# Mamba block on eight cores: weight conversions in smaller pieces, B's diagonals moved from VectorE to GpSimd, the mean's square read from PSUM

## The chip, the cores and the metric

The kernel runs on the eight cores of one Trainium2 chip. Every core computes one of eight sequences (2048 tokens of 1024 features) through the whole network; the cores share weights in HBM, but exchange nothing. The metric is the device time in microseconds of the slowest core. The kernel before takes 2987.8 us (median of three runs, 2981.83 to 2992.01).

## What is computed

A layer with a state-space (Mamba) block, then a feed-forward block, an attention block and the feed-forward block again. The change touches only the first part:

```python
x = x + mamba(_layernorm(x), ...)          # this part
x = x + _L0_ffn_ref(_layernorm(x), ...)
x = x + _L0_attn_b_ref(_layernorm(x), ...)
x = x + _L0_ffn_ref(_layernorm(x), ...)

# mamba
xb, zb = jnp.split(x @ in_proj_w, 2, axis=-1)      # 2 x 2048 channels
xb = silu(causal_conv(xb, conv_w) + conv_b)
zb = silu(zb)
A = -jnp.exp(A_log)
x_dbl = xb @ x_proj_w                              # dt (128), B (16), C (16)
dt = softplus(dt @ dt_proj_w + dt_proj_b)
decay = jnp.exp(dt[..., None] * A)
inp = dt[..., None] * Bm[:, :, None, :] * xb[..., None]
h = decay * h + inp                                # over the tokens, 16 states
y = sum_n(h * C) + xb * D
out = y * zb @ out_proj_w
```

The layer norm needs, for each token, the mean and the variance (mean of the squares less the square of the mean).

## The kernel before

**Tiling.** Features lie on the 128 partitions, tokens on the free axis. The 2048 tokens are four quarters (q) of 512, the 2048 inner channels 16 groups (c) of 128. One step s = 16 q + c computes one group of one quarter; there are 64 steps. A step has 8 pairs (p), two of the 16 states each; P = 8 s + p counts all 512 pairs. Two pairs make a double pair J = P // 2, of which there are 256.

**The chain of a pair.** TensorE multiplies the transposed v = dt * xb with B's diagonals and so spreads B over the tokens (`inp`, 8 matmuls, line 1164). ScalarE makes the two decays (`decay`, line 1350). VectorE runs the two scans (`scan`, line 1495), 512 elements each, reading a decay from SBUF and the input from PSUM. For each double pair GpSimd saves the last column (line 966) and multiplies the states with C (`hc`, line 971, 2048 elements). TensorE adds the four products into y (`sum_y`, line 1188). After four double pairs VectorE multiplies y with silu(z) (`gate`, line 1505). GpSimd also makes v for the next step once a step (line 956), after ScalarE's softplus (line 1334).

**What sets the order.** Nothing is scheduled at run time: `MambaPlan.walk` writes, for every pair, three lists of side work (in projection `z` and `xa`, convolution `xc`, x projection `xp`, out projection `o0`/`o8`, the statistics `st` and `ap` of the next quarter's norm), and each engine walks the pairs in order, its own instructions in program order, with semaphores between engines. `inp(P + 1)` stands ahead of pair P's other work on TensorE; behind it, at even P, stands `sum_y` of the double pair (P - 4) / 2, and behind that the side work. `inp` of pair P waits until scan P - 2 has emptied its PSUM banks. Four buffers hold the states, so the scans may be up to four double pairs ahead of GpSimd.

**B's diagonals.** At s = 16 q - 2, p = 5, thus in pairs 117, 245 and 373, the 16 rows of B for the next quarter are transposed (`b_transpose`, line 1117). `b_diagonals` on VectorE copies them to the tile bt (line 1460) and multiplies an identity with them, both read as broadcasts, to give the tile dg of 4096 elements a partition (line 1467). Quarter 0 does this once before the first scan. dg has two buffers. The new diagonals are first read by `inp(16 * 8 * q)`, 11 pairs later.

**The mean's square.** At the end of a quarter's statistics ScalarE copies the mean from its PSUM bank ("sta") to the SBUF tile mean (line 1258). `variance` on VectorE then multiplies the tile mean with itself (line 1396) and subtracts that from the bank of the squares ("stb", line 1399). `freed` says which semaphore lets the next user of a bank go on: for "sta" the copy, for "stb" the subtraction. This happens six times: before the first step and at the end of steps 1, 16, 32, 55 and 59 (`STATS`). In the last five TensorE's next two jobs are the in projection z of that step, in the bank "sta", and dt of a later step (line 1143), in the bank "stb".

**Weight conversions.** The weights come as float32. GpSimd issues DMAs that convert them to bfloat16 from one HBM tensor to another: the second half of in_proj (`ip_pk` to `ip_bf`) in four DMAs of 512 rows (`cast_in`), the out projection (`op_pk` to `op_bf`) in two DMAs of 512 rows (`cast_out`), at (s, p) = (0, 5), (1, 5), (2, 5) and (4, 1), (5, 1); the first `cast_in` goes out in the first stage. From step 7 on one DMA a step, at p = 1, converts the feed-forward weights. SyncE's queue loads the converted blocks of 128 rows as they are needed (`load_wi` for `ip_bf`, `ld_wo` for `op_bf`, `load_xs` for slices of x); a load waits on the semaphore of its conversion.

Of the kernel before, what the change touches and what calls it, by code (L numbers as in the profile page):

```python
# [10 lines left out]
ALU = mybir.AluOpType  # L11
# [10 lines left out]
NQ = T // TQ  # L22
# [36 lines left out]

    "gp_wi", "gp_v", "gp_cy", "gp_hc",  # L60

# [235 lines left out]
class MambaPlan:  # L297
# [6 lines left out]
    def __init__(self):  # L304
        self.side = {(P, i): [] for P in range(NPAIR) for i in range(3)}
        self.intro, self.outro = [], []
        self.bank, self.before = {}, {}
        self.ip, self.xs, self.xs_before = {}, {}, {}
        self.now = self.intro
        self.held = [False] * 8  # L310
        self.taken = [0] * 8
        self.holder = [None] * 8
        self.banks = 8
        self.turn = 0
        self.silus, self.adds = [], []
        self.slot = 0
        self.ring = {"wi": [0, [True] * 3], "wo": [0, [True] * 2],
                     "cd": [0, [True] * 2], "xs": [0, [True] * 4]}
        self.xs_at = [None] * 4
        self.stores, self.store_at = [0] * 4, {}  # L320
        self.begun = set()
        self.z_done = set()
        self.walk()
# [98 lines left out]
    def work(self, it):  # L422
# [31 lines left out]
        elif kind == "xp":  # L454
# [6 lines left out]
            if hi == 16:  # L461
                self.drop(("xp", q, half))
        elif kind == "bt":
            self.take(it)
            self.now.append(it)
# [136 lines left out]
    def freed(self, name):  # L602
# [4 lines left out]
        if kind == "sta":  # L607
            return "act_mean", n + 1
        if kind == "stb":
# [159 lines left out]
def sp_mamba(sp, C, M):  # L769
    d = C.dram  # L770

    def side(items):
        for it in items:
# [13 lines left out]
            elif kind == "ld_wo":  # L787
                q, m = it[1:]
                n = 8 * q + m
                sp.wait_ge("pe_out", n - 1)  # L790
                sp.wait_ge(f"m_o{m // 4}", 16)
                sp.dma(f"m_wo{n % 2}", flat(C.wo[n % 2]),
# [37 lines left out]
    def load_wi(it):  # L830
# [21 lines left out]
        else:  # L852
            sp.wait_ge(f"m_c{m // 4}", 16)
        sp.dma(f"m_wi{n % 3}", flat(C.wi[n % 3]),
# [78 lines left out]
def gp_mamba(gp, C, M):  # L933
    d, S = C.dram, C.sem

    def side(items):
        for it in items:
            if it[0] == "ld_wi" and M.ip[it[1:]] < 16:
# [8 lines left out]
                if n == 12:  # L947
                    cast_in(4)
            elif it[0] == "v":
                v(it[1])  # L950

    def v(s):
# [22 lines left out]

    def cast_in(b):
        gp.dma(f"m_c{b}", d["ip_bf"][b * 512:(b + 1) * 512, :],
               d["ip_pk"][b * 512:(b + 1) * 512, :])

    def cast_out(b):  # L980
        gp.dma(f"m_o{b}", d["op_bf"][b * 512:(b + 1) * 512, :],
               d["op_pk"][b * 512:(b + 1) * 512, :])

# [16 lines left out]
    gp.dma("m_mask", d["offmc"], d["offm"])  # L1000
    casts = {(0, 5): 5, (1, 5): 6, (2, 5): 7}
    for P in range(NPAIR):
        q, s, c, p = head(P)
        if (s, p) in casts:
            cast_in(casts[s, p])
        elif p == 1 and s in (4, 5):
            cast_out(s - 4)
        elif p == 1 and 7 <= s < 39:
# [3 lines left out]
        if p % 2 == 1:  # L1012
            hc(P // 2)
        for i in range(3):
            side(M.side[P, i])
# [3 lines left out]
def pe_mamba(pe, C, M):  # L1019
# [137 lines left out]
    def inp(P):  # L1157
        q, s, c, p = head(P)
        pe.wait_ge("act_vT", s + 1)
        pe.wait_ge("ve_dg", q + 1)  # L1160
        pe.wait_ge("ve_scan", P - 1)
# [210 lines left out]
def ve_mamba(ve, C, M):  # L1372
# [20 lines left out]
    def variance(q):  # L1393
        mean, r = C.mean[q > NQ], C.rstd[q > NQ]
        ve.wait_ge("act_mean", q + 1)
        ve.e.tensor_tensor(out=r, in0=mean, in1=mean,
                           op=ALU.mult).then_inc(S["ve_var"], 1)
# [60 lines left out]
    def b_diagonals(q):  # L1458
        ve.wait_ge("pe_bt", q + 1)
        ve.e.tensor_copy(  # L1460
            out=C.bt.rearrange("p g (t n) -> p t g n", t=4),
            in_=C.work(M.bank["bt", q]).bitcast(BF16)[:, 0:64]
            .rearrange("p (t g n) -> p t g n", t=4, n=2)
        ).then_inc(S["ve_bt"], 1)
        ve.wait_ge("ve_bt", q + 1)
        ve.wait_ge("pe_inp", 128 * (q - 1))
        ve.e.tensor_tensor(
            out=C.dg[q % 2].rearrange("p g (c n) -> p g c n", n=2),
            in0=C.id64.unsqueeze(1).unsqueeze(3)
# [992 lines left out]
```

## Time and profile before

| | us |
|---|---|
| median of three runs, slowest core | 2987.8 |
| the profiled execution's own time | 2982.72 |
| its slowest core's span (core 4) | 2980.8 |
| spans of the eight cores | 2955.4 to 2980.8 |
| busy, TensorE matmuls | 2429.1 (81%) |
| busy, VectorE | 1876.8 (63%) |
| busy, ScalarE | 1788.5 (60%) |
| busy, GpSimd | 1382.3 (46%) |

The profile is one execution. A busy share is an average over stages: the 64 steps lie from about 127 us to about 1560 us, the feed-forward and attention blocks behind them. Lines name the engine, the source line and output<-input; AR and X are the two big SBUF tensors, ps is PSUM, SPq is SyncE's DMA queue. A number in square brackets is the idle time of the engine ahead of the row, with what released it.

### The profile page before, as it was taken

The numbers are of one execution on the slowest core, as the hardware profiler recorded it, in microseconds if no ns is written. First come the engines' busy times: TensorE is split into PE (matmuls) and PEld (weight loads), VectorE is DVE, ScalarE is ACT, GpSimd is POOL, SyncE is SP. The second block draws the span as 40 slices with busy tenths as digits, with TensorE's granted clock in tenths as the row PEclk, the third lists the DMA queues.
The fourth block names the chain that finished last, engine by engine and source line by source line (L and its number), as shares of the span: only waits on it lengthen the run. The fifth ranks groups of instructions, "written<-read, shape, count | busy, mean of one in ns | idle before, by whom it ended". The sixth has DMA issues, their size and how long they took to land.

```text
span 2980.8 us, 48150 instructions; the slowest of 8 cores (2955.4 to 2980.8 us)
## 1 busy us (share of the span) xinstructions
PE 2429.1 (81%) x16340; PEld 1134.7 (38%) x16340; DVE 1876.8 (63%) x1903; ACT 1788.5 (60%) x2520; POOL 1382.3 (46%) x716
## 2 busy tenths in 40 slices
PE   6655887788877887776667999899878887999999
PEld 2222332233322333332223444344556663444444
DVE  3476999899989999999984643420367673301001
ACT  3465997689876887778762643653243433644643
POOL 2455997689976998888771100100171134100000
PEclk8767998899988999898878999999999997999999
DMA  6645333453344455230115676132101122222234
GB/s 187 155 102 87 82 90 100 119 131 89 71 113 132 109 110 116 65 125 14 47 58 194 187 228 180 57 126 76 39 16 37 30 57 66 64 77 76 78 92 145
DMA packets 129422, 292.35 MB, mean 98 GB/s; under 512 B 16576, under 2 KB 25216, under 8 KB 126736
## 3 DMA queue, kind: packets, MB, share of 16 engines
q1 hardware_dynamic: 125152, 254.37, 28.3%
q0 software_dynamic: 4032, 34.90, 7.6%
q8 instruction: 138, 2.26, 0.3%
q14 instruction: 100, 0.82, 0.1%
HBM read 295.74 MB, written 57.90 MB: 119 GB/s over the span
## 4 chain that ended last, share of the span: by engine, by line
PE 53%; DVE 16%; ACT 14%; issue 11%; DMA 4%; SPq 0%; DVEq 0%; POOL 0%; ACTq 0%; POOLq 0%
PE ps L1998 15%; PE ps L2015 15%; DVE X L1495 11%; ACT AR L1350 8%; PE ps L2077 5%; PE ps L1080 4%; PE ps L1188 3%; PE ps L1164 2%; PE ps L2149 2%; ACT L1350 1%; PE ps L1065 1%; DMA AR<-ip_bf 1%; ACT L1334 1%; DVE AR L1505 1%; PE ps L1094 1%
## 5 line engine op out<-in xcount | busy, mean ns | idle before, releaser
L1495 DVE TENSOR_TENSOR_SCAN X<-AR,ps 128x512 bf16<-128x512 f32 x1024 | 1201.0, 1243 | 80.8 <-PE ps L1164 69.1
L971 POOL TENSOR_TENSOR AR<-X 128x2048 bf16<-128x2048 bf16 x256 | 1040.4, 4064 | 56.4 <-DVE X L1495 56.3
L1350 ACT ACTIVATE AR<-AR 128x512 f32<-128x512 f32 x1024 | 652.4, 711 | 17.1 <-DVE X L1495 16.3
L1998 PE MATMUL ps<-AR 128*128 128x512 bf16 x2048 | 458.1, 387 | 9.1 <-ACT AR L1859 9.1
L1164 PE MATMUL ps<-AR 64*128 64x128 bf16 x4096 | 216.5, 229 | 289.1 <-DVE X L1495 275.5
L2015 PE MATMUL ps<-AR 128*128 128x512 bf16 x2048 | 444.3, 380 | 6.0 <-ACT AR L1859 6.0
L1960 DVE TENSOR_TENSOR X<-AR,X 128x512 f32<-128x512 f32 x64 | 43.4, 692 | 515.6 <-ACT AR L1900 515.2
L1859 ACT ACTIVATE AR<-AR 128x1024 bf16<-128x1024 bf16 x256 | 258.9, 1047 | 145.6 <-DMA AR<-w1c 79.0
L1080 PE MATMUL ps<-X,AR 128*128 128x512 bf16 x1024 | 279.5, 421 | 49.1 <-DMA AR<-ip_bf 23.3
L1188 PE MATMUL ps<-AR 128*128 128x512 bf16 x1024 | 306.8, 428 | 5.7 <-POOL AR L971 5.7
L1164 PEld LDWEIGHTS ps<-AR 64*128 64x128 bf16 x4096 | 131.1, 98 | 473.4 <-issue 473.2
L1998 PEld LDWEIGHTS ps<-AR 128*128 128x128 bf16 x2048 | 203.6, 100 | 265.6 <-issue 34.6
L1622 POOL TENSOR_TENSOR AR<-X 128x512 f32<-128x512 f32 x10 | 12.6, 1263 | 621.9 <-DVE X L1960 381.6
L2015 PEld LDWEIGHTS ps<-AR 128*128 128x128 bf16 x2048 | 200.7, 98 | 249.0 <-issue 8.6
L1882 ACT ACTIVATE AR<-ps,AR 128x1024 bf16<-128x1024 f32 x128 | 153.8, 1203 | 151.7 <-PE ps L1998 148.9
L2077 PE MATMUL ps<-AR 128*128 128x256 bf16 x1536 | 189.5, 285 | 28.6 <-DVE AR L2257 10.1
L1080 PEld LDWEIGHTS ps<-X,AR 128*128 128x128 bf16 x1024 | 104.6, 107 | 200.0 <-issue 111.0
L1900 ACT ACTIVATE AR<-ps,AR 128x512 f32<-128x512 f32 x64 | 46.2, 773 | 220.7 <-PE ps L2015 212.6
L2077 PEld LDWEIGHTS ps<-AR 128*128 128x128 bf16 x1536 | 153.1, 102 | 57.7 <-issue 33.1
L1341 ACT ACTIVATE AR<-ps 128x512 bf16<-128x512 bf16 x64 | 38.2, 597 | 182.9 <-PE ps L1151 182.9
L1188 PEld LDWEIGHTS ps<-AR 128*128 128x128 bf16 x1024 | 91.1, 105 | 125.9 <-issue 50.7
L1134 PE MATMUL ps<-AR 128*128 128x512 bf16 x512 | 124.5, 392 | 4.4 <-DMA AR<-op_bf 3.3
(142 smaller groups left out, 2494.7 us busy)
## 6 DMA issues: line engine op xcount, KB each, us to landing
AR<-w SPq DMA_DIRECT2D x64, 512.0 KB, 5.4
AR<-w1c SPq DMA_DIRECT2D x128, 256.0 KB, 2.7
AR<-w2c SPq DMA_DIRECT2D x128, 256.0 KB, 4.2
AR<-ip_bf SPq DMA_DIRECT2D x112, 256.0 KB, 4.1
AR<-x_fm SPq DMA_DIRECT2D x80, 256.0 KB, 4.9
AR<-op_bf SPq DMA_DIRECT2D x32, 512.0 KB, 5.1
AR<-cdg SPq DMA_DIRECT2D x48, 256.0 KB, 3.6
X<-ip_pk SPq DMA_DIRECT2D x16, 512.0 KB, 5.9
```

Of the source, the lines that this page charges most:

```text
L971: gp.e.tensor_tensor(out=flat(C.hc[J % 2]).rearrange("p (k e) -> p k e", k=2), in0=C.hh[J % 4], in1=C.cbc[q % 2][:, 2 * j:2 * j + 2, :], o ...
L1080: f = pe.e.matmul(b, C.wi[n % 3][:, k, :], C.xn[q % 2][k], start=(k == 0), stop=(k == 7))
L1134: f = pe.e.matmul(b, C.wo[n % 2][:, k, :], C.yz[(16 * q + k) % NYZ], start=(k == 0), stop=(k == 15))
L1164: f = pe.e.matmul(C.bank(2 * (P % 2) + h)[:, tb * 128:tb * 128 + 128], C.vT[s % 2][64 * h:64 * h + 64, tb * 128:tb * 128 + 128], C.dg[q % ...
L1188: f = pe.e.matmul(C.py, C.ident[:], C.hc[J % 2][:, n, :], start=False, stop=(j == 3 and n == 3))
L1350: act.e.activation(out=C.dec[P % 4][:, n, :], in_=C.dtt[s % 2], func=AF.Exp, scale=C.av[:, c, 2 * p + n:2 * p + n + 1]).then_inc(S["act_ex ...
L1495: f = ve.e.tensor_tensor_scan(out=C.hh[J % 4][:, P % 2, n * TQ:(n + 1) * TQ], data0=C.dec[P % 4][:, n, :], data1=b[:, :, n], initial=0.0 i ...
L1859: act.e.sign(out=w, in_=w).then_inc(S["act_sign"], 1)
L1882: act.e.activation(out=C.hact[:, m, :], in_=C.pair(2 * ((40 * (hx % 2) + m) % 3)), func=AF.Gelu, scale=C.al1_t[:, m:m + 1], bias=C.b1_t[:, ...
L1998: i = pe.e.matmul(pairs[m][:, ch * 512:ch * 512 + 512], C.wu[n % NW][:, k, :], xn[ch][:, k, :], start=(k == 0), stop=(k == 7))
L2015: i = pe.e.matmul(b[:, ch * 512:ch * 512 + 512], C.wu[n % NW][:, k, :], C.hact[:, kk, ch * 512:ch * 512 + 512], start=(kk == 0), stop=(kk ...
L2077: f = pe.e.matmul(b[:, 0:256], C.wts[i][:, j, k * 128:k * 128 + 128], C.xu(w)[:, k, :], start=(k == 0), stop=(k == 7))
```

## The change

Three edits. **Conversions:** the three `cast_in` of steps 0 to 2 become six of 256 rows at (0, 5), (1, 1), (1, 5), (2, 1), (2, 5), (3, 1); the two `cast_out` become eight of 128 rows at (3, 5), (4, 1), (4, 5), (5, 1), (5, 5), (6, 1), (6, 5), (7, 5). **Diagonals:** for quarters 1 to 3 VectorE only copies bt; GpSimd multiplies in four pieces of 1024 elements, each behind the `hc` at 2, 4, 6 and 8 pairs after the pair of `b_transpose`; `inp` waits for the piece that it reads. **Mean's square:** the first operand is read from the bank "sta", which is now free only when VectorE has read it.

```diff
@@ class MambaPlan
+        self.bt_at = {}
...
         elif kind == "bt":
+            self.bt_at[it[1]] = self.slot
             self.take(it)
...
         if kind == "sta":
-            return "act_mean", n + 1
+            return "ve_var", 2 * n + 1
@@ sp_mamba
-                sp.wait_ge(f"m_o{m // 4}", 16)
+                sp.wait_ge(f"m_o{m // 4}", 64)
...
-            sp.wait_ge(f"m_c{m // 4}", 16)
+            sp.wait_ge(f"m_c{m // 4}", 16 if m < 20 else 32)
@@ gp_mamba
+    def b_diagonals(q, r):
+
+        gp.wait_ge("ve_bt", q + 1)
+        gp.wait_ge("pe_inp", 128 * (q - 1))
+        gp.e.tensor_tensor(
+            out=C.dg[q % 2][:, 8 * r:8 * r + 8, :]
+            .rearrange("p g (c n) -> p g c n", n=2),
+            in0=C.id64.unsqueeze(1).unsqueeze(3)
+            .broadcast_to([128, 8, 64, 2]),
+            in1=C.bt.rearrange("p g (t n) -> p (g t) n", n=2)
+            [:, 8 * r:8 * r + 8, :].unsqueeze(2)
+            .broadcast_to([128, 8, 64, 2]),
+            op=ALU.mult).then_inc(S["gp_dg"], 1)
...
-    def cast_in(b):
-        gp.dma(f"m_c{b}", d["ip_bf"][b * 512:(b + 1) * 512, :],
-               d["ip_pk"][b * 512:(b + 1) * 512, :])
-
-    def cast_out(b):
-        gp.dma(f"m_o{b}", d["op_bf"][b * 512:(b + 1) * 512, :],
-               d["op_pk"][b * 512:(b + 1) * 512, :])
+    def cast_in(b, r, n):
+        gp.dma(f"m_c{b}", d["ip_bf"][b * 512 + r:b * 512 + r + n, :],
+               d["ip_pk"][b * 512 + r:b * 512 + r + n, :])
+
+    def cast_out(m):
+        gp.dma(f"m_o{m // 4}", d["op_bf"][m * 128:(m + 1) * 128, :],
+               d["op_pk"][m * 128:(m + 1) * 128, :])
...
-        if (s, p) in casts:
-            cast_in(casts[s, p])
-        elif p == 1 and s in (4, 5):
-            cast_out(s - 4)
+        i = 2 * s + (p == 5)
+        if p in (1, 5) and 1 <= i < 7:
+            cast_in(5 + (i - 1) // 2, (i - 1) % 2 * 256, 256)
+        elif p in (1, 5) and 7 <= i < 14:
+            cast_out(i - 7)
+        elif (s, p) == (7, 5):
+            cast_out(7)
         elif p == 1 and 7 <= s < 39:
             cast_ff(s - 7)
...
         if p % 2 == 1:
             hc(P // 2)
+            for n in range(1, NQ):
+                r = (P - M.bt_at[n] - 1) // 2
+                if 0 <= r < 4:
+                    b_diagonals(n, r)
@@ pe_mamba, inp
-        pe.wait_ge("ve_dg", q + 1)
+        if q == 0:
+            pe.wait_ge("ve_dg", 1)
+        else:
+            pe.wait_ge("gp_dg", 4 * (q - 1) + p // 2 + 1)
@@ ve_mamba
-        ve.e.tensor_tensor(out=r, in0=mean, in1=mean,
+        ve.e.tensor_tensor(out=r, in0=C.work(M.bank["sta", q]), in1=mean,
                            op=ALU.mult).then_inc(S["ve_var"], 1)
...
     def b_diagonals(q):
         ve.wait_ge("pe_bt", q + 1)
+        if q == 1:
+            ve.wait_ge("ve_dg", 1)
+        if q >= 2:
+            ve.wait_ge("gp_dg", 4 * (q - 1))
         ve.e.tensor_copy(
...
+        if q > 0:
+            return
```

GpSimd's program from the transposition of quarter 3 on. Before, one multiplication with C (128x2048) follows the other; line 956 is v, the DMA a conversion of an attention weight:

```order
L966 CAST AR<-X 128x4 [waits ve_scan,pe_sum]
L971 TENSOR_TENSOR AR<-X 128x2048
L956 TENSOR_TENSOR AR<-AR 128x512 [waits act_dt,act_xb,pe_vt]
L86 DMA woc<-wopk 32x16384
L966 CAST AR<-X 128x4 [waits ve_scan,pe_sum]
L971 TENSOR_TENSOR AR<-X 128x2048
```

After the change (line 987 is `hc`, 972 is v, 958 the new piece):

```order
L987 TENSOR_TENSOR AR<-X 128x2048
L958 TENSOR_TENSOR AR<-AR 128x1024 [waits ve_bt,pe_inp]
L972 TENSOR_TENSOR AR<-AR 128x512 [waits act_dt,act_xb,pe_vt]
L86 DMA woc<-wopk 32x16384
L982 CAST AR<-X 128x4 [waits ve_scan,pe_sum]
L987 TENSOR_TENSOR AR<-X 128x2048
L958 TENSOR_TENSOR AR<-AR 128x1024
L982 CAST AR<-X 128x4 [waits ve_scan,pe_sum]
L987 TENSOR_TENSOR AR<-X 128x2048
L958 TENSOR_TENSOR AR<-AR 128x1024
L982 CAST AR<-X 128x4 [waits ve_scan,pe_sum]
L987 TENSOR_TENSOR AR<-X 128x2048
```

Four pieces stand behind four successive `hc`, with one v among them; the next quarters' places look the same.

VectorE's program at the same place, before (1495 is a scan, ps0 and ps1 its inputs):

```order
L1495 SCALAR_TENSOR_TENSOR X<-AR,ps1 128x512 [waits act_exp]
L1460 COPY AR<-ps2 128x4x8x2 [waits pe_bt]
L1467 TENSOR_TENSOR AR<-AR 128x4096 [waits ve_bt]
L1495 SCALAR_TENSOR_TENSOR X<-AR,ps0 128x512 [waits pe_inp,gp_hc,act_exp]
```

and after the change:

```order
L1525 SCALAR_TENSOR_TENSOR X<-AR,ps1 128x512 [waits act_exp]
L1489 COPY AR<-ps2 128x4x8x2 [waits pe_bt,gp_dg]
L1525 SCALAR_TENSOR_TENSOR X<-AR,ps0 128x512 [waits pe_inp,gp_hc,act_exp]
```

The multiplication of 4096 elements is gone from between two scans; the copy stays.

GpSimd's conversions in step 3 and 4 after the change, where before there was one DMA of 64x16384 in step 4:

```order
L86 DMA op_bf<-op_pk 16x16384
L982 CAST AR<-X 128x4 [waits ve_scan,pe_sum]
L987 TENSOR_TENSOR AR<-X 128x2048
L982 CAST AR<-X 128x4 [waits ve_scan,pe_sum]
L987 TENSOR_TENSOR AR<-X 128x2048
L972 TENSOR_TENSOR AR<-AR 128x512 [waits act_dt,act_xb,pe_vt]
L86 DMA op_bf<-op_pk 16x16384
```

Two double pairs lie between two conversions.

## Rows read from the trace of the kernel before

**Rows 1.** Windows: us, busy PE, PEld, DVE, ACT, POOL; clock, DMA share, GB/s.
```profile
300.00:400.00 100.00, 83.40 (x656) 36.16 (x653) 99.27 (x97) 93.52 (x150) 94.23 (x51) 0.98 0.34 84
```
**Rows 2.** Waits of TensorE: us in total, times, longest.
```profile
PE ps L1080 <- DMA AR<-ip_bf: 23.3, 5, 19.8
```
**Rows 3.** Timeline of core 4, 262 to 300 us: start, us, engine, line.
```profile
266.12 0.54 POOL L86 DMA_DIRECT2D op_bf<-op_pk  x1
...
267.90 1.81 SPq L86 DMA_DIRECT2D AR<-ip_bf  x2
...
288.93 3.57 PE L1080 MATMUL ps<-X,AR 128*128 128x512 bf16 x8 [19.76 <-DMA AR<-ip_bf]
...
293.21 2.33 DVE L1495 TENSOR_TENSOR_SCAN X<-AR,ps 128x512 bf16<-128x512 f32 x2 [19.89 <-PE ps L1164]
```
**Rows 4.** Core 2: its span, and its scans at the same place.
```profile
core 2: 2966.3 us, clock 0.921
...
293.06 3.44 DVE L1495 TENSOR_TENSOR_SCAN X<-AR,ps 128x512 bf16<-128x512 f32 x3 [5.25 <-PE ps L1164]
```
**Rows 5.** DMA issues: KB each, median us to landing.
```profile
w1c<-w1pk POOLq DMA_DIRECT2D x16, 512.0 KB, 6.1
...
ip_bf<-ip_pk POOLq DMA_DIRECT2D x4, 1024.0 KB, 11.4
op_bf<-op_pk POOLq DMA_DIRECT2D x2, 2048.0 KB, 21.8
```
**Rows 6.** Timeline of core 4, 138 to 160 us.
```profile
140.44 0.55 POOL L86 DMA_DIRECT2D ip_bf<-ip_pk  x1
...
146.19 12.56 SPq L86 DMA_DIRECT2D AR<-x_fm  x6
...
156.18 2.33 DVE L1495 TENSOR_TENSOR_SCAN X<-AR,ps 128x512 bf16<-128x512 f32 x2 [5.97 <-PE ps L1164]
```
**Rows 7.** Timeline of core 4, 1176 to 1216 us.
```profile
1180.54 4.07 POOL L971 TENSOR_TENSOR AR<-X 128x2048 bf16<-128x2048 bf16 x1
...
1181.03 7.87 DVE L1467 TENSOR_TENSOR AR<-AR 128x4096 bf16<-128x4096 bf16 x1
...
1188.82 9.47 DVE L1495 TENSOR_TENSOR_SCAN X<-AR,ps 128x512 bf16<-128x512 f32 x8
...
1195.97 3.48 PE L1080 MATMUL ps<-X,AR 128*128 128x512 bf16 x8
...
1200.02 4.80 DVE L1495 TENSOR_TENSOR_SCAN X<-AR,ps 128x512 bf16<-128x512 f32 x4 [1.74 <-PE ps L1164]
```
**Rows 8.** The source lines, durations ns min/median/max.
```profile
L1467 DVE TENSOR_TENSOR AR<-AR x4: 4426/7662/7865, 118.0 to 1181.0; 128x4096 bf16<-128x4096 bf16 x4
...
L971 POOL TENSOR_TENSOR AR<-X x256: 4046/4063/4090, 132.0 to 1556.7; 128x2048 bf16<-128x2048 bf16 x128
...
L956 POOL TENSOR_TENSOR AR<-AR x64: 1147/1156/3262, 120.2 to 1519.8; 128x512 bf16<-128x512 f32 x64
```
**Rows 9.** Timeline of GpSimd at 2165 and 2485 us: a product written with a stride, and without.
```profile
2168.39 2.39 POOL L1646 TENSOR_TENSOR AR<-AR 128x512 bf16<-128x512 f32 x1
...
2486.89 1.26 POOL L1646 TENSOR_TENSOR AR<-AR 128x512 bf16<-128x512 f32 x1
```
**Rows 10.** Timeline of core 4, 875 to 894 us, at the end of step 32.
```profile
878.18 4.05 POOL L971 TENSOR_TENSOR AR<-X 128x2048 bf16<-128x2048 bf16 x1
878.76 4.03 DVE L1396 TENSOR_TENSOR AR<-AR 128x512 f32<-128x512 f32 x1 [0.92 <-ACT AR L1258]
878.80 1.89 PE L1080 MATMUL ps<-X,AR 128*128 128x512 bf16 x8 [0.89 <-ACT AR L1258]
...
882.89 0.69 DVE L1399 TENSOR_TENSOR AR<-ps,AR 128x512 f32<-128x512 f32 x1
...
883.73 0.38 PE L1143 MATMUL ps<-AR 128*128 128x512 bf16 x1 [3.04 <-DVE AR L1399]
...
891.12 2.45 DVE L1495 TENSOR_TENSOR_SCAN X<-AR,ps 128x512 bf16<-128x512 f32 x2 [2.84 <-PE ps L1164]
```

More of the change, by code:

```diff
@@ L58 @@
     "ve_scan", "ve_dd", "ve_yz",
-    "gp_wi", "gp_v", "gp_cy", "gp_hc",
+    "gp_dg", "gp_wi", "gp_v", "gp_cy", "gp_hc",
     "gp_lsum", "act_lsq", "pe_lsq", "pe_lmn", "ve_lst", "act_lrs",
@@ L947, in side @@
                 if n == 12:
-                    cast_in(4)
+                    cast_in(4, 0, 512)
             elif it[0] == "v":
                 v(it[1])
+    def b_diagonals(q, r):
[10 more added lines that the diff above has]
+            op=ALU.mult).then_inc(S["gp_dg"], 1)
     def v(s):
@@ L1000, in gp_mamba @@
     gp.dma("m_mask", d["offmc"], d["offm"])
-    casts = {(0, 5): 5, (1, 5): 6, (2, 5): 7}
     for P in range(NPAIR):
         q, s, c, p = head(P)
-        if (s, p) in casts:
-            cast_in(casts[s, p])
-        elif p == 1 and s in (4, 5):
-            cast_out(s - 4)
+        i = 2 * s + (p == 5)
[5 more added lines that the diff above has]
+            cast_out(7)
         elif p == 1 and 7 <= s < 39:
@@ L1464, in b_diagonals @@
         ).then_inc(S["ve_bt"], 1)
-        ve.wait_ge("ve_bt", q + 1)
-        ve.wait_ge("pe_inp", 128 * (q - 1))
+        if q > 0:
+            return
+        ve.wait_ge("ve_bt", 1)
         ve.e.tensor_tensor(
-            out=C.dg[q % 2].rearrange("p g (c n) -> p g c n", n=2),
+            out=C.dg[0].rearrange("p g (c n) -> p g c n", n=2),
             in0=C.id64.unsqueeze(1).unsqueeze(3)
```

## The prediction

> **What bounds the kernel now.** I first read the busy shares by stage. In the middle of the Mamba block VectorE is busy 99.3 us of 100 and GpSimd 94.2 [rows 1], so VectorE paces the steps and GpSimd has about 6% to spare. A microsecond of work taken from VectorE is therefore worth a microsecond only as long as GpSimd, and TensorE behind it, keep up. Then I read who waited for whom, and the timeline wherever VectorE is not at 99%. Three things stand out, one for each edit.
>
> The longest wait of the block is a weight load. At 266.1 us GpSimd issues a conversion of 2048 KB, at 267.9 SyncE issues loads of in_proj blocks, and TensorE stands until 288.9, the scans with it for 19.9 us [rows 3]. A conversion of this size lands 21.8 us after its issue [rows 5], and 266.1 + 21.8 = 287.9 is when the load lands too: it came behind the conversion. A smaller case is at 140 to 156 us: a conversion of 1024 KB (11.4 us to landing, rows 5), then loads of x at 146.2, and the scans idle for 5.97 us [rows 6].
>
> The product that makes B's diagonals takes 7.66 us at the median of four, but 4.43 at the least, which was the one ahead of the first scan [rows 8]. The row at 1181.03 shows why: GpSimd's product began at 1180.54 and ends at 1184.61; from there to the end of VectorE's row (1188.90) it is 4.3 us [rows 7]. VectorE held still until GpSimd's instruction was over. The mean's square is the same: 4.03 us, of which GpSimd's instruction takes all up to 882.23 [rows 10]. The subtraction behind it, of the same size but with one operand in PSUM, takes 0.69.
>
> **The change, part by part.** The sum is made against core 4's span of 2980.8 us; the profiled execution took 2982.7, the median of the runs is 2987.8, so 5.1 are added at the end.
>
> (a) Conversions. The 21.8 us become 6.1 for a piece of 512 KB [rows 5]. A load issued 1.8 us behind it lands 4 to 5 us later instead of 21. Sixteen such pieces already go out from step 7 on, at one a step, and all waits for in_proj loads but the long one add up to 23.3 - 19.8 = 3.5 us [rows 2]. So the 19.9 us go on core 4. But the metric is the slowest core: core 2 ends at 2966.3 with a pause of only 5.25 at this place [rows 4], so it is next. Without the pauses it ends at 2961.0 and core 4 at 2960.9. The gain is 2980.8 - 2961.0 = 19.8. At 140 us the conversion lands 5.3 us earlier (11.4 - 6.1), at about 146.5, so at most 5.3 of the 5.97 us go; the slice of x still needs its own time from its issue at 146.2, so I take a third of that: 1.8. Against that stand nine more conversions issued in steps 0 to 7, each about 0.55 us of GpSimd [rows 6], and thirteen small ones that can each delay a load by up to 6 us. GpSimd's step is 4 x 4.25 + 1.16 + 2 x 0.55 = 19.3 us (4.25 is 4.06 and the small copy), VectorE's 8 x 2.37 + about 1 = 20.0 (9.47 us for four pairs, rows 7), so the issues are covered. If the cover failed they would cost 5 us. I take off 3.6 for loads still delayed. **Sum: 18.** Bounds: 0 if loads are delayed as before, 24 with no pause left.
>
> (b) Diagonals. VectorE loses 7.9 us at 1181, three times in all (23 us). GpSimd gains four pieces of 1024 elements. No row shows a product with two broadcast operands on GpSimd. From below: the flat product, 4063 ns for 2048 elements [rows 8], so 2.05 us. From above: a product of 512 elements written with a stride takes 2.39 us where the flat one takes 1.26 [rows 9], so 4.8 us for 1024. The writes here are dense and the reads only repeat neighbours, so I take 2.1, near the flat row. The Trainium skill (GPSIMD Engine Reference, section 7, Performance pitfalls for Q7 kernels) puts the surcharge on reads whose step is over 8 bytes, about +50%; the steps here are 4 bytes at most, so by it the piece costs the flat price. Rows 9 show +90% for a stride of 32 bytes.
>
> Now the walk from 1181.0 with these numbers, at 2.37 us a pair. The scans of pair 118 start at 1181.0, not 1188.8. GpSimd's product of pairs 118 and 119 runs from 1185.8 to 1190.0, the first piece to 1192.1, v to 1193.3, then product and piece by turns: the products end at 1197.5, 1203.8, 1210.1 and, behind the fourth piece, 1216.4. TensorE's `sum_y` of a double pair stands ahead of the input matmuls for scans six pairs later, and takes about 1.6 us with them. So the product that ends at 1203.8 allows the scan of the tenth pair at 1205.4, which is just when VectorE gets there (10 pairs and one gate). The next one allows the twelfth at 1211.7 where VectorE is ready at 1210.2, and the last costs no more, since TensorE waits there for its in projection in any case. GpSimd's backlog of four pieces, 8.4 us, is thus mostly taken by the slack of about three pairs between a product and the scan that depends on it. I count 1.2 us lost, so 6.7 of 7.9 gained. The pause of 1.74 us behind the product [rows 7], which comes from a half-speed in projection after TensorE's idle time (3.48 us against 1.89 in rows 10), may go as well; I count nothing for it. **Sum: 3 x 6.7 = 20.** With 4.8 us a piece the last products end 11 us later, and each place loses 3.5.
>
> (c) Mean's square. The instruction falls from about 3.8 to 0.69, the price of its neighbour. But TensorE's in projection, which took the bank right after the copy, now waits 0.8 us for it, and dt comes behind that: 878.8 + 0.8 + 1.9 = 881.5 instead of 883.7. The scans' next pause is on TensorE (2.84 us at 891.12, rows 10), so the place is worth 2.2, not 3.3: VectorE's spare microsecond goes into that wait. Four such places give 8.8. At the end of step 1 the in projection runs to the old end anyway: 0.5. Before the first step the square was short: 0.7. **Sum: 10.** Bounds: 4 x 0.9 = 4, if ScalarE's silu, now next to dt, holds the chain; 17 if all of VectorE's time counts.
>
> Together 18 + 20 + 10 = 48: span 2933, profiled execution 2935, median 2987.8 - 48 = **2940 us**.
>
> **The rivals.**
>
> *GpSimd's pieces are dear, but not absurdly.* At 4.8 us a piece the 20 us of (b) become -10: 2970 us; at 3.4 they are about +6: 2954. For it: no row has such operands. Against: GpSimd's price follows the number of elements in every flat row.
>
> *The split gives nothing.* The same bytes go through the same engines. If loads are slowed by sharing and not by standing behind, thirteen small delays replace one long one: 2940 + 18 = 2958 us. Against it stands that the load landed with the end of the conversion and not at twice its own time, and that the sixteen pieces of 512 KB cost 3.5 us in all. Beside this: the Trainium skill (DMA: Bandwidth & Descriptors, section SWDGE vs HWDGE vs iDMA) says that each DMA engine goes round-robin between its queues, those fed by GpSimd and by SyncE apart. By that rule the load would not have stood for 20 us and the split would leave 2958. Rows 3 speak against it.
>
> *Slower: GpSimd takes VectorE's place as the bound at the ends of three quarters.* If a broadcast read starts anew for every two elements, a piece could cost several times the flat price. Beyond 4.8 us each further microsecond costs four at each place. The other edits bring 28 us, or 9.3 a place, so the change loses from 4.8 + (9.3 - 3.5) / 4 = 6.3 us a piece, three times the flat price. At 8.5 us each place loses 18: 2987.8 - 28 + 55 = 3015 us. VectorE's own run of the same operands at 4.43 us for 4096 is flat, which speaks against it.
>
> **How the numbers follow.** Forecast, all three edits pay: 66%. Dear pieces (2945 to 2975): 14%. The split gives nothing or little: 10%. GpSimd the bound and near or over the old time: 7%. Some further loss that I don't see, up to 2980: 3%. The range for 8 in 10 runs from 2922 (no pause left on any core, the pauses behind the diagonals gone too, most of VectorE's time in (c)) to 2964 (half of the dear case, or the split without effect). About 0.3%, 9 us, is what a measurement of this kernel tells from no change. Faster by more: 0.90. Within: 0.05. Slower: 0.05.
>
> **What would show it.** In the changed kernel's profile: no wait of TensorE on ip_bf over 6 us, and conversions landing in about 6 or 11 us; `b_diagonals` on GpSimd, twelve rows of 1024 elements at 2.0 to 2.3 us; no row of 4096 elements on VectorE after the first scan; the square at 0.69 us, six times; the scans' idle time on TensorE about 20 us shorter, with pauses of 1 to 2 us at the ends of quarters 0 to 2. The prediction is wrong if a piece takes over 3.4 us, if scans wait for `sum_y` by over 4 us at those places, or if a core still stands for a load by 10 us.

## The result, and the profile after

The changed kernel took **2945.39 us** at the median of its runs (2939.33 to 2952.89), the kernel before 2985.37 beside it: a ratio of **0.9865** with an interval of 0.9835 to 0.9895, so 40 us less. The forecast was 2940 in a range of 2922 to 2964. The profiled execution took 2946.21 us. Some executions of every kernel show a lower granted clock on the cores of one die and take some per cent longer; they are left out of the ratios and medians here. The first view of its page gives the span and the busy times, the view by cores the slowest and the fastest core.

```profile
span 2944.6 us, 48183 instructions; the slowest of 8 cores (2924.0 to 2944.6 us)
PE 2412.4 (82%) x16340; PEld 1129.1 (38%) x16340; DVE 1837.4 (62%) x1900; ACT 1787.3 (61%) x2520; POOL 1405.3 (48%) x737
```
```profile
core 0: 2924.0 us, clock 0.926
...
core 5: 2944.6 us, clock 0.925
```

VectorE has 39 us less work than before, GpSimd 23 us more: the diagonals have changed sides, and the mean's squares are shorter. The source lines confirm it (durations in ns: least, median, largest, then the first and last start).

```profile
L958 POOL TENSOR_TENSOR AR<-AR x12: 1884/1892/1899, 451.3 to 1174.0; 128x1024 bf16<-128x1024 bf16 x12
L1421 DVE TENSOR_TENSOR AR<-ps,AR x5: 691/692/692, 20.9 to 1338.7; 128x512 f32<-128x512 f32 x5
L1421 DVE TENSOR_TENSOR X<-ps,X x1: 692/692/692, 1424.3 to 1424.3; 128x512 f32<-128x512 f32 x1
```

A piece of diagonals costs 1.89 us (2.1 was taken, up to 4.8 feared), and the mean's square 0.69 us six times, where [rows 10] has 4.03. The Trainium skill (SBUF — State Buffer, section Who interferes with whom) says that a VectorE instruction with two SBUF inputs contends with a GpSimd instruction that reads SBUF, and one with at most one SBUF input doesn't, outside VectorE's two-port modes. The trace agrees: with one of the two operands in PSUM the product takes 0.69 us also where it runs beside a GpSimd product (core 5, at 846.17 us, under GpSimd's 4.06 us from 845.55). The DMA issues (KB of each, median us to landing) answer to [rows 5]:

```profile
op_bf<-op_pk POOLq DMA_DIRECT2D x8, 512.0 KB, 5.7
ip_bf<-ip_pk POOLq DMA_DIRECT2D x6, 512.0 KB, 6.3
```

And the place of the long wait, [rows 3]: between 200 and 400 us the windows (us; busy TensorE, its loads, VectorE, ScalarE, GpSimd; clock, DMA share, GB/s) show the engines busy.

```profile
200.00:300.00 100.00, 71.23 (x515) 29.89 (x513) 89.58 (x90) 77.88 (x120) 84.09 (x50) 0.84 0.44 96
300.00:400.00 100.00, 85.08 (x664) 36.79 (x664) 98.84 (x95) 92.86 (x152) 97.87 (x55) 0.97 0.45 99
```

The second row answers to [rows 1]: VectorE 98.8 of 100 us, GpSimd now 97.9 where it was 94.2, with 55 instructions for 51. The two stretches hold somewhat different pairs, as the new one is earlier in the program by the pause saved; but they agree that GpSimd has only some 2 to 6% to spare.

So three steps look as forecast. But TensorE's list of waits does not:

```profile
PE ps L1102 <- DMA AR<-ip_bf: 18.0, 3, 7.1
PE ps L1213 <- POOL AR L987: 7.6, 4, 2.9
```

Before there was one long wait among five for in_proj blocks, 19.8 of 23.3 us [rows 2]. Now this core has three, of 5.3 to 7.1 us, one at the end of each of the quarters 0 to 2, and the other cores have them at these ends too (up to 8.3 us, on core 1). Here is the last, the timeline of core 5 (start, us, engine, line; in brackets the engine's idle time ahead of it and what released it) at the place of [rows 7]:

```profile
1142.88 9.48 DVE L1525 TENSOR_TENSOR_SCAN X<-AR,ps 128x512 bf16<-128x512 f32 x8
...
1143.90 0.37 SPq L86 DMA_DIRECT2D X<-c_hbm  x1
1144.37 0.52 SPq L86 DMA_DIRECT2D AR<-ip_bf  x1
...
1145.45 1.63 SPq L86 DMA_DIRECT2D AR<-ip_bf  x1
...
1148.01 4.05 POOL L987 TENSOR_TENSOR AR<-X 128x2048 bf16<-128x2048 bf16 x1
...
1152.03 1.89 POOL L958 TENSOR_TENSOR AR<-AR 128x1024 bf16<-128x1024 bf16 x1
...
1154.53 3.57 PE L1102 MATMUL ps<-X,AR 128*128 128x512 bf16 x8 [5.35 <-DMA AR<-ip_bf]
...
1158.89 1.28 DVE L1525 TENSOR_TENSOR_SCAN X<-AR,ps 128x512 bf16<-128x512 f32 x1 [6.53 <-PE ps L1189]
```

The scans go straight on at 1142.88, where VectorE made diagonals before. Eight scans later they stand for 6.5 us, since TensorE has no weights for its in projection, which then runs in 3.57 us (3.48 in [rows 7], 1.89 in [rows 10]). The issues of the same stretch tell why:

```profile
X<-c_hbm SPq DMA_DIRECT2D x1, 2048.0 KB, 9.7
...
AR<-ip_bf SPq DMA_DIRECT2D x2, 256.0 KB, 10.2
```

The load of 256 KB was issued 0.5 us behind the broadcast of C to all partitions, 2048 KB on the same queue, and lands just behind it, at 1144.37 + 10.2 = 1154.6. The median of the 112 such loads is 3.9 us. Here TensorE was ready for this in projection at 1154.53 - 5.35 = 1149.2, 5.3 us behind the issue of the broadcast. Before, SyncE issued the same transfers in the same order, the broadcast at 1182.0 on core 4, but TensorE ran this in projection only at 1195.97 [rows 7], 14 us behind it, because VectorE's product lay between. The transfer hid under the product; that is a reading of two timelines so far, and the experiments below test it.

To see what each stretch of the program gained, I read from each trace when the first scan of a given pair starts, took the median of that over the eight cores, and subtracted. This table serves for the experiments too. Each row is one profiled execution.

```
pairs            2-52    116-134  244-262  372-392  sum of three
before           169.3    56.1     54.7     60.0      170.8
after            154.3    53.3     53.3     57.0      163.6
after_again      154.6    52.5     55.7     56.4      164.6
e1_cast          154.7    55.6     55.5     58.4      169.5
e3_mean          168.3    56.4     55.6     59.1      171.1
e4_defer         154.7    49.9     50.2     54.6      154.7
e5_before_defer  166.5    55.6     55.4     59.0      170.0
e7_spread        154.4    48.1     48.3     53.0      149.4
e7_again         154.3    48.1     48.3     53.3      149.7
e8_twice         153.3    58.1     58.3     61.8      178.2
e9_eighths       154.0    50.7     51.2     58.0      159.9

pairs            134-150  262-280  440-452  452-464  476-488  488-500
before            61.8     70.3     38.2     29.9     35.6     31.8
after             60.9     66.5     36.7     28.7     34.1     29.9
e1_cast           63.7     70.1     38.0     29.8     35.6     32.0
e3_mean           60.3     67.6     36.5     28.7     34.1     30.0
```

Pairs 2 to 52 hold the conversions, the three columns behind them the ends of quarters 0 to 2 with the diagonals, the lower table the ends of steps 16, 32, 55 and 59 with a mean's square, the last two with the twelve pairs behind them. Core by core the three places together take 168.4 to 172.5 us before, 157.7 to 165.2 in the changed kernel, 154.2 to 155.3 in e4_defer and 148.9 to 150.3 in e7_spread, so these four do not overlap (one core of after_again, at 169.3, lies outside its kernel's range). The median over the cores of the last pair's first scan went from 1540.4 to 1504.1 us, 36.3 less; on the core that gets there last, from 1554.1 to 1514.3.

### The profile page after: what moved, and what is told of

It is laid out like the page before. It is cut to its first block, busy times and chain, and to the rows that moved or that the text cites. A ratio compares the mean times of both kernels' runs of the same rounds, so it can differ in the third digit from the quotient of the medians.

```text
span 2944.6 us, 48183 instructions; the slowest of 8 cores (2924.0 to 2944.6 us)
## 1 busy us (share of the span) xinstructions
PE 2412.4 (82%) x16340; PEld 1129.1 (38%) x16340; DVE 1837.4 (62%) x1900; ACT 1787.3 (61%) x2520; POOL 1405.3 (48%) x737
## 4 chain that ended last, share of the span: by engine, by line
PE 52%; DVE 16%; ACT 14%; issue 11%; DMA 5%; POOL 1%; DVEq 0%; SPq 0%; ACTq 0%; POOLq 0%
PE ps L2028 15%; PE ps L2045 14%; DVE X L1525 11%; ACT AR L1375 8%; PE ps L2107 5%; PE ps L1102 4%; PE ps L1213 3%; PE ps L1189 2%; ACT L1375 1%; PE ps L2179 1%; DMA AR<-w2c 1%; PE ps L1087 1%; ACT L1359 1%; PE ps L1156 1%; DMA AR<-ip_bf 1%
## 5 line engine op out<-in xcount | busy, mean ns | idle before, releaser
L2045 PE MATMUL ps<-AR 128*128 128x512 bf16 x2048 | 446.2, 381 | 10.7 <-ACT AR L1889 10.7
L1102 PE MATMUL ps<-X,AR 128*128 128x512 bf16 x1024 | 269.0, 409 | 49.8 <-DMA AR<-ip_bf 18.0
```

The source lines that it names most:

```text
L1102: f = pe.e.matmul(b, C.wi[n % 3][:, k, :], C.xn[q % 2][k], start=(k == 0), stop=(k == 7))
L2045: i = pe.e.matmul(b[:, ch * 512:ch * 512 + 512], C.wu[n % NW][:, k, :], C.hact[:, kk, ch * 512:ch * 512 + 512], start=(kk == 0), stop=(kk ...
```

## The experiments

### One edit at a time

Three kernels that each make one of the three edits, the two others as before. **e1_cast** has the conversions alone (the diff is against the changed kernel):

```diff
@@ inp
-        if q == 0:
-            pe.wait_ge("ve_dg", 1)
-        else:
-            pe.wait_ge("gp_dg", 4 * (q - 1) + p // 2 + 1)
+        pe.wait_ge("ve_dg", q + 1)
@@ variance
-        ve.e.tensor_tensor(out=r, in0=C.work(M.bank["sta", q]), in1=mean,
+        ve.e.tensor_tensor(out=r, in0=mean, in1=mean,
```

> The conversions alone are split and spread; diagonals and the mean's square stay as before. My theory: the long stall at 270 to 290 us goes on every core and nothing else changes, so -17 to -20 us against before (2966 to 2970). The marks of the whole change (pairs 2 to 52, median of the cores) moved by 4.5 - 2.1 + 12.6 = 15 us. Rival, the split gives nothing: 0.

Measured: ratio 0.9953 (0.9936 to 0.9970), 14 us less, with 9 to 19 in the interval, where 17 to 20 were expected. By the medians pairs 2 to 52 take 14.6 us less. Pairs 134 to 150, which this edit does not touch, take 1.9 us more: two profiles can differ by this much in one stretch.

**e2_diag** has the diagonals on GpSimd in four pieces alone (again against the changed kernel):

```diff
+    casts = {(0, 5): 5, (1, 5): 6, (2, 5): 7}
...
-        if p in (1, 5) and 1 <= i < 7:
-            cast_in(5 + (i - 1) // 2, (i - 1) % 2 * 256, 256)
-        elif p in (1, 5) and 7 <= i < 14:
-            cast_out(i - 7)
-        elif (s, p) == (7, 5):
-            cast_out(7)
+        if (s, p) in casts:
+            cast_in(casts[s, p])
+        elif p == 1 and s in (4, 5):
+            cast_out(s - 4)
```

> Only B's diagonals move to GpSimd. The prediction's term: -20 us, if the places are worth 6.7 us each. Theory A (the in_proj load for the last z of the quarter stands behind the 2048 KB broadcast of C, which VectorE's long product covered before): 1.4 to 3 us a place, so -5 to -9 us, with TensorE waiting 2 to 7 us for ip_bf at pairs 120 to 122, 248 to 250, 376 to 378. Theory B (GpSimd's backlog of four pieces holds the scans): the same total, but TensorE waits for hc and not for ip_bf.

Measured: 0.9957 (0.9932 to 0.9982), 13 us less, with 5 to 20 in the interval. That was above the 5 to 9 that I expected by then and under the 20 of the prediction. On cores 4 to 7 of its profile (clock 0.918 to 0.924) the three places together take 157.3 to 164.7 us, 168.4 to 172.5 before, and TensorE waits at each place 2.2 to 5.9 us for ip_bf and at most 1.5 us for `hc`. This is what theory A of the expectation asked for, not theory B, and it holds without the other two edits.

**e3_mean** has the mean's square alone (against the kernel before):

```diff
-        ve.e.tensor_tensor(out=r, in0=mean, in1=mean,
+        ve.e.tensor_tensor(out=r, in0=C.work(M.bank["sta", q]), in1=mean,
```

> Only the mean's square is read from PSUM. The prediction's term: -10 us (2.2 at each of four places, 1.2 at the other two). The marks of the whole change gave 11 (0.9, 3.8, 1.5 and 4.9). If the gain came from shifted collisions with the other edits it would be under 5.

Measured: 0.9977 (0.9958 to 0.9996), 7 us less, with 1 to 12 in the interval. The first four stretches of the lower table that hold the squares themselves (134-150, 262-280, 440-452, 476-488) take 1.5, 2.7, 1.7 and 1.5 us less, 7.4 in all. But at steps 55 and 59 the gain goes on behind them: a pause of about 1.2 us at pairs 457 and 489, ten pairs behind the square, is gone as well. With pairs 452 to 464 and 488 to 500 the four places give 10.2 us here and 10.7 in the changed kernel (the expectation's 4.9 seems to read on from pair 452). It comes from this edit: pairs 440 to 464 and 476 to 500 together take 134.2 to 135.8 us on every core of before, e1_cast, e2_diag and e5_before_defer, and 128.4 to 131.6 in the kernels with it. In pairs 2 to 52, with the square of step 1, it is 1.0. The three single edits add up to 34 us, all of them together gave 40; the intervals are wide enough for both.

### The load behind C's broadcast

The theory from the timeline above: at the end of each quarter the broadcast stands ahead of an in_proj load, and a part of what the diagonals gave to VectorE is lost again there. **e4_defer** is the changed kernel with the broadcast four pairs later in SyncE's program, behind those loads. C is first read for the next quarter, so nobody waits for it. Nothing is left out.

```diff
@@ sp_mamba
         sp.dma("m_bs", rows, C.bcr[16:32, :])
+        if q == 0:
+            spread_c(q)
+
+    def spread_c(q):
+        rows = d["c_hbm"][(q % 2) * 16:(q % 2) * 16 + 16, :]
         sp.wait_ge("m_bs", 16 * (q + 1))
...
             side(M.side[P, i])
+        for n in range(1, NQ):
+            if P == M.bt_at[n] + 4:
+                spread_c(n)
```

> The changed kernel, with the 2048 KB broadcast of C for quarters 1 to 3 issued four pairs after the transposition, behind the loads of both in_proj blocks, instead of ahead of them. Theory A: the waits for ip_bf at those three places go, and with them 3 to 5 us each: 10 to 15 us under the changed kernel, ratio to before 0.982 (2930 to 2936). Theory B (GpSimd's backlog): no gain, ratio 0.9865 as the changed kernel.

Measured: 0.9841 (0.9827 to 0.9856), 7 us under the changed kernel by the ratios, whose intervals overlap (10 to 15 were expected). The places are clearer. SyncE's queue on its slowest core, and the scans there:

```profile
1140.55 0.32 SPq L86 DMA_DIRECT2D AR<-ip_bf  x1
...
1141.43 0.38 SPq L86 DMA_DIRECT2D AR<-ip_bf  x1
1141.97 0.37 SPq L86 DMA_DIRECT2D X<-c_hbm  x1
```
```profile
1140.70 14.17 DVE L1533 TENSOR_TENSOR_SCAN X<-AR,ps 128x512 bf16<-128x512 f32 x12
```

```profile
AR<-ip_bf SPq DMA_DIRECT2D x2, 256.0 KB, 4.6
```

The loads go first and land in 4.6 us, and twelve scans run without a pause where the changed kernel stands after eight. The three places took 154.7 us where the changed kernel took 163.6: 8.9 us less.

**e5_before_defer** is the control: the same late broadcast in the kernel before, where VectorE's product ought to hide the load.

> The kernel before with only the late broadcast of C. Theory A says the load's wait lay under VectorE's long product: no change, within 3 us (ratio 0.999 to 1.001). If the broadcast cost the old kernel time too, it would be faster by 9 us as in the changed one.

Measured: 1.0005 (0.9982 to 1.0029), and 170.0 us at the three places for 170.8. So the place of the broadcast cost nothing before, and became a wait only when VectorE's 7.9 us were gone.

### What GpSimd's pieces cost

With that wait gone TensorE's list for 1128 to 1190 us in e4_defer has another on top of it, next to the ordinary wait for scans:

```profile
PE ps L1197 <- DVE X L1533: 11.9, 9, 1.9
PE ps L1221 <- POOL AR L995: 7.4, 4, 3.1
```

In the changed kernel the same stretch has only this:

```profile
PE ps L1213 <- POOL AR L987: 1.3, 1, 1.3
```

`sum_y` waits for GpSimd's products with C: the backlog that my walk took to be absorbed. In the changed kernel GpSimd catches up while TensorE stands for the load, 5.3 us in this stretch; so taking away the load's wait is worth only 3.0 us a place. **e8_twice** is e4_defer with every piece of diagonals made twice, the second behind the first. The output and all other work stay the same.

```diff
             op=ALU.mult).then_inc(S["gp_dg"], 1)
+        gp.wait_ge("gp_dg", 8 * (q - 1) + 2 * r + 1)
+        gp.e.tensor_tensor(
+            out=C.dg[q % 2][:, 8 * r:8 * r + 8, :]
...
@@ inp
-            pe.wait_ge("gp_dg", 4 * (q - 1) + p // 2 + 1)
+            pe.wait_ge("gp_dg", 8 * (q - 1) + 2 * (p // 2) + 2)
```

> As e4_defer, with each of the four pieces made twice: 7.6 us more on GpSimd at each of the three places. The prediction's walk says that beyond about 2 us a piece each further microsecond costs up to four at a place: at 3.8 us a piece 4 to 6 us a place, 12 to 18 us over e4_defer (2947 to 2953). If GpSimd's slack takes it all: 2935.

Measured: 0.9925 (0.9892 to 0.9959), 25 us over e4_defer by the ratios, where 12 to 18 were expected. The three places take 23.5 us more, for 12 x 1.89 = 22.7 us of work added. TensorE's wait, 430 to 500 us:

```profile
PE ps L1231 <- POOL AR L1005: 16.1, 5, 4.6
```

Between 1.9 and 3.8 us a piece, a microsecond of price costs 23.5 / 3 / 1.89 = 4.1 us at a place: GpSimd's work counts in full, all four pieces of it.

**e7_spread** is e4_defer with the four pieces at 2, 6, 10 and 12 pairs behind the transposition, so that GpSimd has time between them.

```diff
-                r = (P - M.bt_at[n] - 1) // 2
-                if 0 <= r < 4:
-                    b_diagonals(n, r)
+                if P - M.bt_at[n] in (2, 6, 10, 12):
+                    b_diagonals(n, (2, 6, 10, 12).index(P - M.bt_at[n]))
```

> As e4_defer, but GpSimd's four pieces stand behind the products 2, 6, 10 and 12 pairs after the transposition instead of 2, 4, 6, 8. With the load out of the way TensorE waits 6 to 7 us a place for GpSimd's product. If that backlog holds the scans, 1 to 3 us a place less than e4_defer: 2927 to 2932. If it does not: 2935, as e4_defer. Above that, if inp waits for the last piece.

Measured: 0.9829 (0.9801 to 0.9858), and the same kernel once more, on another chip:

> The late broadcast of C with the pieces at 2, 6, 10 and 12 pairs, once more: 48 to 53 us at the three places, 9 to 13 us below the changed kernel.

0.9840 (0.9816 to 0.9864), medians 2934.95 and 2936.41 us. The runs cannot tell this from e4_defer. The places can: 149.4 and 149.7 us for 154.7, 1.8 us each, and TensorE waits 5.0 us for `hc` at the first place, in waits of at most 1.6, where e4_defer has 7.2 with waits of up to 3.0. Part of it is given back behind the places: pairs 134 to 150 and 262 to 280 take 61.5 and 69.3 us, 60.7 and 67.8 in e4_defer.

```profile
PE ps L1220 <- POOL AR L995: 5.0, 5, 1.6
```

**e9_eighths** goes one step on: eight pieces of 512 elements, one at each `hc` from 2 to 16 pairs behind the transposition.

```diff
-                if P - M.bt_at[n] in (2, 6, 10, 12):
-                    b_diagonals(n, (2, 6, 10, 12).index(P - M.bt_at[n]))
+                r = (P - M.bt_at[n]) // 2 - 1
+                if 0 <= r < 8:
+                    b_diagonals(n, r)
```

> As e7, with eight pieces of 512 elements behind the eight products from 2 to 16 pairs after the transposition. If GpSimd's backlog is what is left, its peak falls from about 6 to 4 us: 1 to 2 us a place less than e7, 2928 to 2932. If what is left is ScalarE's chain behind the two activations (the pause of 2.8 us that e7 still has there), no change. If the last piece comes late for inp: slower by some us, with TensorE waiting for b_diagonals.

Measured: 0.9909 (0.9890 to 0.9927), 2960.38 us: slower than e7_spread, the last of the three cases in the expectation. The line of the pieces on the slowest core, and TensorE's wait for them between 430 and 500 us:

```profile
L966 POOL TENSOR_TENSOR AR<-AR x24: 1028/1028/1047, 460.3 to 1202.6; 128x512 bf16<-128x512 bf16 x24
```
```profile
PE ps L1221 <- POOL AR L995: 3.8, 3, 1.7
PE ps L1197 <- POOL AR L966: 3.5, 1, 3.5
```

The work is hardly more (24 x 1.03 = 24.7 us for 22.7), but a piece now comes too late for the input matmuls that read it, a wait of 3.5 us here and of 21.2 us over the whole kernel, in seven waits. And the backlog reaches the next step, where the side work is heavier: pairs 134 to 150 took 65.8 us for 61.5, pairs 262 to 280 72.0 for 69.3. The wait for a late piece is seen; how the loss divides between it and the backlog was not tried.

### What the long load stands behind

The prediction held that a load stands behind the bytes of a conversion issued ahead of it. The rival was that the size of one DMA does not matter and the load is only slowed by sharing. **e6_bunch** has all three edits, but the out projection's eight conversions of 512 KB go out four at a time, at the two places of before: small DMAs, and the old lump of bytes.

```diff
-        elif p in (1, 5) and 7 <= i < 14:
-            cast_out(i - 7)
-        elif (s, p) == (7, 5):
-            cast_out(7)
+        elif p == 1 and s in (4, 5):
+            for m in range(4 * s - 16, 4 * s - 12):
+                cast_out(m)
```

> The changed kernel, but the eight conversions of op_pk (512 KB each) are issued four at a time at the two old places. Size as in the change, bytes in flight as before. Theory of the prediction (a load stands behind all the bytes converted ahead of it): the stall of up to 20 us at pair 41 is back, pairs 32 to 52 take 58 to 62 us and not 48.5, ratio to before 0.991. Rival (the size of one DMA is what blocks, loads slip in between): 48.5 and 0.9865.

Measured: 0.9918 (0.9887 to 0.9950), 16 us over the changed kernel by the ratios, whose intervals just overlap. But by the medians pairs 32 to 52 took 51.7 us, not 58 to 62. The pause of the scans is back on three cores only: 11.1 us on core 3, 13.1 on core 4, 7.3 on core 6, at most 3.1 on the others. On core 4:

```profile
259.17 1.98 POOL L86 DMA_DIRECT2D op_bf<-op_pk  x4
...
274.66 0.56 SPq L86 DMA_DIRECT2D AR<-cdg  x1
...
282.53 3.57 PE L1115 MATMUL ps<-AR 128*128 128x512 bf16 x8 [11.84 <-DMA AR<-cdg]
...
287.24 9.00 DVE L1524 TENSOR_TENSOR_SCAN X<-AR,ps 128x512 bf16<-128x512 f32 x8 [13.07 <-PE ps L1188]
```

So 2048 KB at a time can hold a load in four DMAs as well as in one, as cores 3, 4 and 6 show, but whether it does depends on where the load falls. Before, too, core 4 stood for 19.9 us and core 2 for 5.25 [rows 3, 4]. It is half a confirmation: spacing the conversions matters for the slowest core. That one DMA of 2048 KB is worse than four of 512 in a row is not borne out by e5_before_defer, whose program is that of the kernel before up to here, with the two conversions of 2048 KB. At this place TensorE stands 14.4 to 21.0 us for a load on four cores of the kernel before and 7.8 on a fifth, but only 10.9 to 12.1 on four cores of e5_before_defer and at most 3.7 on the others; here it is 10.2 and 11.8 on cores 3 and 4. Core 4 of e5_before_defer:

```profile
285.47 3.57 PE L1104 MATMUL ps<-AR 128*128 128x512 bf16 x8 [10.98 <-DMA AR<-cdg]
```

So the length of this pause changes from one execution to the next with the same conversions, and the 19.9 us of [rows 3] were at its upper end. The Trainium skill (DMA: Bandwidth & Descriptors, section SWDGE vs HWDGE vs iDMA) has the DMA engines go round-robin between the queues fed by GpSimd and by SyncE. The load of [rows 3] did not behave so; the loads on the five spared cores may have.

### The changed kernel once more

> The changed kernel once more, on the chip of the other two, to set it against them: 2940 to 2948, ratio 0.985 to 0.988. Its marks at the three places are to repeat 53, 53 and 57 us.

Measured, on another chip, beside e7_again and e9_eighths: 0.9863 (0.9845 to 0.9881), 2947.09 us. This confirms the first result: 164.6 us at the three places (52.5, 55.7 and 56.4) for 163.6. By the medians the order of the three is e7_spread, the changed kernel, e9_eighths; the intervals of the first two ratios overlap, their places (149.7 and 164.6 us) do not.

## Why the prediction was near, point by point

**What bounds the kernel.** VectorE paces the steps, and a microsecond off it counts as long as GpSimd keeps up. That held, and e8_twice shows how soon GpSimd does not.

**(a) Conversions: 18 predicted, 14 measured alone (9 to 19).** The long pause went on every core. By the medians the stretch with all the conversions gave 15.0 us: 12.6 in pairs 32 to 52 (19.8 were counted, from the slowest core), 4.5 in pairs 2 to 16 (1.8 were counted, for the load of x), and 2.1 were lost in pairs 16 to 32 (3.6 were taken off, for loads still delayed). The term is at the upper end of what the runs allow: a size. It was read from one execution, whose pause on core 4 was a long one (e5_before_defer has 11.0 us there). The fourteen conversions (thirteen in the prediction) hold TensorE for less than 3 us at the old place, on every core.

**(b) Diagonals: 20 predicted, 13 measured alone (5 to 20), 7.2 by the medians at the three places in the full change.** This is the step that failed: 2.4 us a place instead of 6.7. The piece was even cheaper than taken, so the rivals with dear pieces are out. Two sentences of the walk were wrong: one on a wait that it did not follow to its source, one on a backlog that it took too lightly.

It said that the last product "costs no more, since TensorE waits there for its in projection in any case", and did not ask when that projection's weights come. They come behind C's 2048 KB, 10 us after issue. e4_defer gives 8.9 us back, 3.0 a place, e5_before_defer nothing: shown. The forecast asked for no wait of TensorE on ip_bf over 6 us. On the slowest core there is one, of 7.1 us at the end of quarter 1, and four other cores have one or more too, through a broadcast and not through a conversion.

And the backlog, "mostly taken by the slack of about three pairs", was counted as 1.2 us lost at a place (the walk's own times give 1.5). With the load's wait gone, e4_defer gains 16.1 us at the places (170.8 - 154.7), 5.4 each of the 7.9, so 2.5 are lost, although a piece costs 1.89 and not 2.1. The slope was right: e8_twice gives 4.1 us a place for each microsecond of a piece, the walk 3.8 between 2.1 and 4.8 us ((6.7 + 3.5) / 2.7). It was the start that was too low: e7_spread finds 1.8 us at each place by spreading the same pieces. With the late broadcast and the spread pieces the places give 21.4 us (170.8 - 149.4), of which 2.3 are lost again in the two stretches behind them. This is near the forecast's 20, but of a kernel that the forecast was not made for.

**(c) Mean's square: 10 predicted, 7 measured alone (1 to 12), 10.7 by the medians at the four places in the full change.** The end of step 32, to be held against [rows 10]:

```profile
846.17 0.69 DVE L1421 TENSOR_TENSOR AR<-ps,AR 128x512 f32<-128x512 f32 x1 [0.96 <-ACT AR L1283]
846.97 0.69 DVE L1424 TENSOR_TENSOR AR<-ps,AR 128x512 f32<-128x512 f32 x1
847.01 1.89 PE L1102 MATMUL ps<-X,AR 128*128 128x512 bf16 x8 [1.69 <-DVE AR L1421]
...
848.73 0.38 PE L1165 MATMUL ps<-AR 128*128 128x512 bf16 x1
...
855.00 2.45 DVE L1525 TENSOR_TENSOR_SCAN X<-AR,ps 128x512 bf16<-128x512 f32 x2 [2.64 <-ACT AR L1375]
```

The in projection waits 1.69 us where it waited 0.89, the 0.8 that was foreseen. From the square to dt it is 2.56 us instead of 4.97, the 2.4 come near the 2.2 predicted. The pause behind it stays (2.64 us for 2.84), but the scans now wait for ScalarE's decay and no longer for TensorE, and from the square to the scan behind the pause it is 8.83 us instead of 12.36: 3.5 here. At steps 55 and 59 the pause grows. These are its rows at step 59, before (core 4) and after (core 5):

```profile
1480.12 4.79 DVE L1495 TENSOR_TENSOR_SCAN X<-AR,ps 128x512 bf16<-128x512 f32 x4 [1.11 <-PE ps L1164]
```
```profile
1433.11 5.01 DVE L1525 TENSOR_TENSOR_SCAN X<-AR,ps 128x512 bf16<-128x512 f32 x4 [2.64 <-ACT AR L1375]
```

This is what the prediction had as its lower bound, ScalarE holding the chain: of the 3.2 us that the square gives, 1.5 stay behind this pause. The pause ten pairs later then goes, which the prediction did not have. In e3_mean the four places give 1.4, 2.7, 2.8 and 3.2 us, 10.2 for the 8.8 of the sum. The size is right, the way to it only in part: one loss and one gain that nobody had counted make up for each other.

**The slowest core.** The sum was made for core 4, and the metric went with it. Up to the last scan it does what was said: 39.8 us less on the last core (1554.1 to 1514.3). But the core that ends last is now core 5. It starts pair 511 at 1505.1, near the median; from there to the end it takes 1439.4 us, the others 1426.6 to 1434.6. So the span fell by 36.2 us only. There TensorE waits several times for out projection weights:

```profile
1533.40 7.07 PE L1156 MATMUL ps<-AR 128*128 128x512 bf16 x32 [2.19 <-DMA AR<-op_bf]
...
1548.01 5.30 PE L1156 MATMUL ps<-AR 128*128 128x512 bf16 x16 [2.47 <-DMA AR<-op_bf]
```

By the medians this tail went from 1429.5 to 1432.8 us in the changed kernel, but it is 1430.9 in its second run, 1433.8 in e1_cast, 1432.9 in e3_mean and 1430.9 in the control e5_before_defer, and single cores of e1_cast and e3_mean reach 1439.6. So a part of the missing 8 us lies there, and since kernels without the diagonals or without the conversions have it as well, I can't put it down to an edit. It stays open.

**The total.** Up to the last scan the medians give 15.0 us for (a), 7.2 for (b) and 10.7 for (c), 32.9 of the 36.3; the rest is spread over stretches that no edit touches. How much such a rest can be is seen in e5_before_defer, which is 4.8 us ahead of the kernel before at the last scan of its one profile and equal to it in the runs (1.0005). So 40 for 48 is nearer than the steps were: (b) alone fell short by 12.8 us, and that the total missed by 8 only is in part luck.

## What to carry to other kernels

When an instruction is taken off the engine that paces a stage, list every transfer that is issued around it, and ask of each when its consumer now comes: a load behind a large transfer on the same queue costs nothing only as long as something else is waited for. On an engine with a few per cent to spare, count added work in full until a doubled copy of it shows otherwise; spread it wide, but no wider than its reader allows and not into the next heavy stretch. When a table of stretches shows what an edit gave, read on behind the place until the difference stops changing. Large background transfers are best issued in pieces with time between them, and their effect read on all cores, since the pause falls on some of them only.

## What the hardware did that I had not expected

- GpSimd's product of two broadcast reads took 1.89 us for 1024 elements and 1.03 for 512, thus 1.85 to 2.0 ns an element, close to the flat product's 2.0 (4.06 us for 2048, [rows 8]). The Trainium skill (GPSIMD Engine Reference, section 7) puts its surcharge on reads with a step of over 8 bytes, and the trace agrees.
- A load of 256 KB behind a broadcast of 2048 KB on the same queue landed 10.2 us after its issue, together with the broadcast (9.7 us from an issue 0.5 us earlier), for 3.9 at the median.
- Four conversions of 512 KB in a row made the scans of three cores of eight stand for 7 to 13 us and hardly those of the others. One of 2048 KB made TensorE wait 14.4 to 21.0 us on four cores in one execution and 10.9 to 12.1 in another.
